# Embedding tower: gathers in units of 32 rows, z kept by column and sample, and a new order of the stages

### What is the reference?

```python
e = jnp.stack([tbl_0[ids[:, 0]], ..., tbl_49[ids[:, 49]]], axis=1)   # 512 x 50 x 16
gram = jnp.einsum('bid,bjd->bij', e, e)
z = gram[:, I, J]                                                    # 512 x 1225, I < J
h = jnp.concatenate([z, dense_ctx], axis=1)                          # 512 x 1241
h = jnp.maximum(h @ W_top1 + b_top1, 0.0)                            # 512 x 512
h = jnp.maximum(h @ W_top2 + b_top2, 0.0)                            # 512 x 256
y = h @ W_top3                                                       # 512 x 1
```

### What was edited?

- A gather brings 32 rows of each of four column groups (128 rows as before), and six gathers belong to one step; turning a step is twelve matmuls of 32x32.
- `gram` and `z` are laid out by column and sample. In the steps of chunks 1 and 2, ScalarE and VectorE write the high and low part straight from PSUM (`take`); `split_z` is gone.
- Steps 11 and 12 join `EARLY`.
- Masks are taken by pairs of fields.
- Two of the three middle tables are loaded at once into the space of `bd`, and `w1` is loaded ahead of the third.
- Chunks 3, 4 and 5 form one group of the second layer, and the stages have other places among the steps.

```diff
-BLOCKS = LOCALS * GATHERED // P
-assert LOCALS * GATHERED % P == 0
-GATHERS = BLOCKS * GROUPS
-
-
-def pieces_of(k):
-
-    at = k * STEP_ROWS
-    return [(j, at - j * P) for j in range(at // P, (at + STEP_ROWS - 1) // P + 1)]
-
-
-EARLY = range(1, 11)
+UNITS = STEP_ROWS // QUAD
+SIDES = P // QUAD
+HALVES = GROUPS // SIDES
+assert STEP_ROWS % QUAD == 0 and HALVES == 2
+PER_STEP_GATHERS = UNITS * HALVES
+GATHERS = STEPS * PER_STEP_GATHERS
+
+
+EARLY = range(1, 13)
...
-GROUPED = [[0], [1], [2], [3], [4, 5]]
+GROUPED = [[0], [1], [2], [3, 4, 5]]
...
-Z_PIECES = [slice(0, 32), slice(32, 80), slice(80, P)]
+HALF_SAMPLES = PER_STEP // 2
+assert all(len(CHUNKS[c]) == 4 and CHUNKS[c][0] % 4 == 0 for c in SPLIT)
+SPLIT_STEPS = {k: SPLIT.index(c) for c in SPLIT for k in CHUNKS[c]}
+
+
+def whole_steps(n):
+
+    return sum(k not in SPLIT_STEPS for k in range(n))
...
-        z = sb("z", [P, BATCH, K1])
-
-        qh = z[:, :, :].rearrange("p b k -> p (b k)").bitcast(u8)[:, 0:2 * PICKED * BATCH]
+        z = sb("z", [P, BATCH * K1])
...
-        z_hi = sb("z_hi", [P, P, K1], f32r)
-        z_lo = sb("z_lo", [P, P, K1], f32r)
+        z_hi = sb("z_hi", [P, len(SPLIT), K1, P], f32r)
+        z_lo = sb("z_lo", [P, len(SPLIT), K1, P], f32r)
...
         def pairs_at(k, b, part):
 
-            v = gram[part:part + QUAD, k % 2, b // 2, b % 2 * GROUPS * K1:(b % 2 + 1) * GROUPS * K1]
-            return v.rearrange("p (o c) -> p o c", c=K1)
+            v = gram_at(k, b // 2)[part:part + QUAD, :].rearrange("p (c s) -> p s c", c=K1)
+            return v[:, b % 2 * GROUPS:(b % 2 + 1) * GROUPS, :]
 
         def z_at(k, half):
 
-            at = k * PER_STEP + half * PER_STEP // 2
-            return z[:, at:at + PER_STEP // 2, :].rearrange("p s c -> p (s c)")
+            c = [k in chunk for chunk in CHUNKS].index(True)
+            at = ((k - CHUNKS[c][0]) * 2 + half) * HALF_SAMPLES
+            return z_of(c)[:, :, at:at + HALF_SAMPLES]
+
+        def z_of(c):
+
+            at = CHUNKS[c][0] * PER_STEP * K1
+            return z[:, at:at + samples(c) * K1].rearrange("p (c s) -> p c s", c=K1)
+
+        def split_at(part, k, half):
+
+            at = (2 * (k % 4) + half) * HALF_SAMPLES
+            return part[:, SPLIT_STEPS[k], :, at:at + HALF_SAMPLES]
+
+        def pairs_of(k, half):
+
+            return gram_at(k, half).rearrange("p (c s) -> p c s", c=K1)
...
-            for k in range(BLOCKS):
-                for o in range(GROUPS):
-                    n = k * GROUPS + o
-                    pool.indirect_dma_start(
-                        out=emb[:, k, o * DIM:(o + 1) * DIM], out_offset=None, in_=table[:, :],
-                        in_offset=bass.IndirectOffsetOnAxis(ap=rows[:, n:n + 1], axis=0)).then_inc(gathered[k], 16)
+            for k in range(STEPS):
+                for u in range(UNITS):
+                    for h in range(HALVES):
+                        n = (k * UNITS + u) * HALVES + h
+                        pool.indirect_dma_start(
+                            out=emb[:, k, u, h * DIM:(h + 1) * DIM], out_offset=None, in_=table[:, :],
+                            in_offset=bass.IndirectOffsetOnAxis(ap=rows[:, n:n + 1], axis=0)).then_inc(gathered[k], 16)
...
-            sp.dma_start(raw_mid(0), mids_in[:, 0, :, :]).then_inc(mids_here[0], 16)
+            for m in range(2):
+                sp.dma_start(raw_mid(m), mids_in[:, m, :, :]).then_inc(mids_here[m], 16)
...
             sp.wait_ge(lo_ready, 3)
-            for m in range(1, MIDS):
-                sp.dma_start(raw_mid(m), mids_in[:, m, :, :]).then_inc(mids_here[m], 16)
-            sp.wait_ge(mid_lo_ready, 3 * MIDS)
             for i, part in enumerate(PIECES):
                 sp.dma_start(w1[:, part, :], w1_in[:, part, :]).then_inc(w1_here[i], 16)
+            sp.wait_ge(mid_lo_ready, 3)
+            sp.dma_start(raw_mid(2), mids_in[:, 2, :, :]).then_inc(mids_here[2], 16)
...
-                parts = pieces_of(k)
-                for j, at in parts:
-                    pe.wait_ge(gathered[j], 16 * GROUPS)
-                    chosen = const[:, C_ID + at:C_ID + at + STEP_ROWS]
-                    mm = nc.tensor.matmul(tr[:, 0:STEP_ROWS], emb[:, j, :], chosen,
-                                          start=j == parts[0][0], stop=j == parts[-1][0])
+                pe.wait_ge(gathered[k], 16 * PER_STEP_GATHERS)
+                for u in range(UNITS):
+                    for q in range(SIDES):
+                        own = slice(QUAD * q, QUAD * (q + 1))
+                        mm = nc.tensor.matmul(tr[own, QUAD * u:QUAD * (u + 1)], emb[own, k, u, :],
+                                              const[own, C_ID + QUAD * q:C_ID + QUAD * (q + 1)], start=True, stop=True)
                 mm.then_inc(turned, 1)
...
-                    if k == 0:
-                        pe.wait_ge(z_lo_ready, len(Z_PIECES) * (SPLIT.index(c) + 1))
                     for part in PIECES:
                         if k == part.start and c == SPLIT[0]:
                             pe.wait_ge(w1_lo_ready, part.stop)
-                    nc.tensor.matmul(h1p[:, :], z_lo[:, :, k], w1_hi[:, k, :], start=k == 0, stop=False)
-                    nc.tensor.matmul(h1p[:, :], z_hi[:, :, k], w1_lo[:, k, :], start=False, stop=False)
-                    mm = nc.tensor.matmul(h1p[:, :], z_hi[:, :, k], w1_hi[:, k, :], start=False, stop=k == K1 - 1)
+                    of_hi, of_lo = [part[:, SPLIT.index(c), k, :] for part in (z_hi, z_lo)]
+                    nc.tensor.matmul(h1p[:, :], of_lo, w1_hi[:, k, :], start=k == 0, stop=False)
+                    nc.tensor.matmul(h1p[:, :], of_hi, w1_lo[:, k, :], start=False, stop=False)
+                    mm = nc.tensor.matmul(h1p[:, :], of_hi, w1_hi[:, k, :], start=False, stop=k == K1 - 1)
...
-            middle = {7: [(turn, 0)], 11: [(turn, 1)], 13: [(top1, 2, 12)], 14: [(top1, 3, 10)]}
-            after = {3: [(top1, 0, 0, 2)], 4: [(top1, 0, 2, 6)], 5: [(top1, 0, 6, 12)], 6: [(top1, 0, 12)],
-                     7: [(top2, 0)], 8: [(top1, 1, 0, 6)], 9: [(turn_y, 0), (top1, 1, 6, 12)], 10: [(top1, 1, 12)],
-                     11: [(top2, 1), (top1, 2, 0, 4)], 12: [(turn_y, 1), (top1, 2, 4, 12)],
-                     13: [(turn, 2), (top1, 3, 0, 6), (top2, 2), (top1, 3, 6, 10)],
-                     14: [(turn_y, 2), (turn, 3), (top1, 4), (start_with_bias,), (top2, 3), (turn, 4)],
-                     15: [(top1, 5), (turn_y, 3), (turn, 5), (top2, 4), (turn_y, 4)]}
+            middle = {8: [(turn, 0)], 12: [(turn, 1)], 13: [(top1, 2, 5, 8)], 14: [(turn, 2), (turn_y, 1), (top1, 3, 0, 2)],
+                      15: [(turn, 3), (top1, 4), (top2, 2)]}
+            after = {3: [(top1, 0, 0, 3)], 4: [(top1, 0, 3, 6)], 5: [(top1, 0, 6, 9)], 6: [(top1, 0, 9, 12)],
+                     7: [(top1, 0, 12)], 8: [(top1, 1, 0, 3)], 9: [(top2, 0), (top1, 1, 3, 6)], 10: [(top1, 1, 6, 9)],
+                     11: [(turn_y, 0), (top1, 1, 9)], 12: [(top1, 2, 0, 3), (top2, 1), (top1, 2, 3, 5)],
+                     13: [(top1, 2, 8)], 14: [(top1, 3, 2)],
+                     15: [(turn, 4), (start_with_bias,), (top1, 5), (turn_y, 2), (turn, 5), (top2, 3), (turn_y, 3)]}
...
+            def take(k):
+
+                act.wait_ge(gram_half, k + 1)
+                if k not in SPLIT_STEPS:
+                    nc.scalar.copy(z_at(k, 0), pairs_of(k, 0)).then_inc(z_a, 1)
+                    return
+                nc.scalar.copy(split_at(z_hi, k, 0), pairs_of(k, 0)).then_inc(z_hi_ready, 1)
+                act.wait_ge(gram_ready, k + 1)
+                nc.scalar.copy(split_at(z_hi, k, 1), pairs_of(k, 1)).then_inc(z_hi_ready, 1)
+
+            middle = {15: [(copy_h1, 4)]}
+            after = {3: [(split_w1, 0, 1, 2)], 4: [(split_w1, 3, 4, 5)], 5: [(split_w1, 6, 7, 8)],
+                     6: [(split_w1, 9, 10, 11, 12)], 7: [(copy_h1, 0)], 11: [(copy_h1, 1)], 13: [(copy_h1, 2)],
+                     14: [(copy_h1, 3)], 15: [(copy_h1, 5)]}
...
-            def mask(g):
-                dve.wait_ge(picked, g + 1)
+            def mask(pair):
+
+                g = 2 * pair
+                dve.wait_ge(picked, g + 2)
                 if g >= NMK:
                     dve.wait_ge(summed, g // PER - 1)
-                nc.vector.scalar_tensor_tensor(out=masked[:, g % NMK, :], in0=qh[:, 1, g, :],
-                                               scalar=const[:, C_H:C_H + 1], in1=pick[:, g % 4, :],
+                nc.vector.scalar_tensor_tensor(out=masked[:, g % NMK:g % NMK + 2, :], in0=qh[:, 1, g:g + 2, :],
+                                               scalar=const[:, C_H:C_H + 1], in1=pick[:, g % 4:g % 4 + 2, :],
                                                op0=ALU.is_equal, op1=ALU.mult).then_inc(masked_ready, 1)
...
-                if g >= 2:
-                    mask(g - 2)
+                if g % 2 and g >= 3:
+                    mask(g // 2 - 1)
...
+            def take(k):
+
+                if k not in SPLIT_STEPS:
```

(79 more changed lines are left out.)

### Where does the old version spend its time?

How to read it: one execution, slowest core, us unless ns; L and a number is a source line. 1 busy time by engine, 2 the same in 40 slices (tenths; PEclk the granted TensorE clock), 3 DMA queues, 4 the chain that set the end, 5 groups by cost and what they waited for, 6 DMA issues and landing times.

```text
span 171.5 us, 4040 instructions
## 1 busy us (share of the span) xinstructions
PE 135.3 (79%) x1638; PEld 97.3 (57%) x1638; DVE 100.4 (59%) x248; ACT 69.9 (41%) x147; POOL 100.3 (58%) x100
## 2 busy tenths in 40 slices
PE   0028698998899997879997769977869899694864
PEld 0024226555577855767875769955859755343421
DVE  3229899899999917946729983146240510716021
ACT  2236464594659608734629902054030401213010
POOL 2777787777878777777777777777776000000000
PEclk9999879999999999999999999999999999999699
DMA  5699999600000898000000001000010000000000
GB/s 127 176 346 371 383 317 307 240 13 4 6 10 6 276 427 294 12 12 10 11 6 8 10 6 12 6 12 6 6 12 6 6 0 0 6 0 0 4 0 0
DMA packets 8084, 14.79 MB, mean 86 GB/s; under 512 B 2817, under 2 KB 5505, under 8 KB 7682
## 3 DMA queue, kind: packets, MB, share of 16 engines
q1 hardware_dynamic: 4418, 12.85, 20.6%
q0 software_dynamic: 3072, 0.79, 4.7%
q10 hardware_dynamic: 576, 0.89, 1.7%
HBM read 14.49 MB, written 0.03 MB: 85 GB/s over the span
## 4 chain that ended last, share of the span: by engine, by line
PE 53%; DVE 25%; DMA 8%; ACT 6%; issue 4%; SPq 2%; DVEq 0%; ACTq 0%
PE h1p L452 11%; DVE bd L797 6%; DMA w<-in_tabs 5%; PE h1p L460 5%; PE gram L516 4%; PE gram L394 4%; PE h1p L461 4%; PE h1p L462 4%; PE gram L396 3%; DVE masked L725 3%; DVE onehot L743 3%; PE gram L452 3%; DVE w_lo L732 2%; DVE z_lo L853 2%; PE h2p L485 2%
## 5 line engine op out<-in xcount | busy, mean ns | idle before, releaser
L304 POOL DMA_INDIRECT emb<-in_table,rows x96 | 100.1, 1042 | 32.0 <-issue 28.9
L797 DVE TENSOR_SCALAR bd<-xt,const 128x200 f32<-128x200 f32 x90 | 23.5, 328 | 32.1 <-ACT xt L644 29.8
L379 PE MATMUL gram<-onehot,hi 128*128 128x512 f32 x23 | 11.9, 516 | 15.2 <-DVE onehot L743 14.6
L516 PE MATMUL gram<-bd,xt 128*32 128x80 f32 x512 | 16.5, 237 | 8.1 <-DVE bd L797 8.1
L452 PE MATMUL h1p<-w,z 128*128 128x512 f32 (+2 forms) x74 | 22.0, 618 | 0.9 <-ACT z L691 0.9
L644 ACT COPY xt<-tr 128x96 f32<-128x96 f32 x16 | 3.9, 241 | 45.1 <-PE tr L424 44.1
L725 DVE SCALAR_TENSOR_TENSOR masked<-z,const,gram 128x512 f32<-128x512 uint8 x26 | 19.0, 737 | 4.2 <-PE gram L370 3.2
L516 PEld LDWEIGHTS gram<-bd,xt 128*32 128x32 f32 x512 | 12.3, 112 | 11.2 <-DVE bd L797 10.3
L379 PEld LDWEIGHTS gram<-onehot,hi 128*128 128x128 f32 x23 | 5.0, 217 | 22.1 <-issue 13.3
L652 ACT ACTIVATE bd<-xt,const 128x200 f32<-128x200 f32 x38 | 15.2, 454 | 1.4
L521 PE MATMUL gram<-bd,xt 128*32 128x24 f32 (+1 forms) x512 | 14.6, 188 | 0.0
(11 more groups left out here) (88 smaller groups left out, 240.3 us busy)
## 6 DMA issues: line engine op xcount, KB each, us to landing
z<-scratch SPq DMA_DIRECT2D x3, 768.0 KB, 6.9
w<-in_mids SPq DMA_DIRECT2D x3, 768.0 KB, 6.5
emb<-in_table,rows POOLq DMA_INDIRECT x96, 2.4
w<-in_w SPq DMA_DIRECT2D x1, 1536.0 KB
w<-in_w SPq DMA_DIRECT2D x1, 1280.0 KB, 7.0
w<-in_tabs SPq DMA_DIRECT2D x1, 1024.0 KB, 9.1
w<-in_w SPq DMA_DIRECT2D x2, 512.0 KB, 4.0
w<-in_tabs SPq DMA_DIRECT2D x1, 896.0 KB, 7.0
```

What stands on the lines that cost most here:

```text
L304: pool.indirect_dma_start(out=emb[:, k, o * DIM:(o + 1) * DIM], out_offset=None, in_=table[:, :], in_offset=bass.IndirectOffsetOnAxis(ap=r ...
L379: nc.tensor.matmul(pick[:, g % 4, :], hi[:, g, :], onehot[:, g % NOH, :], start=True, stop=False)
L516: nc.tensor.matmul(pairs_at(k, b, QUAD * t)[:, :, 0:SET], xt[:, k, b, SET * t:SET * t + QUAD], moving[:, :, SET * t:SET * (t + 1)], start= ...
L797: cp = nc.vector.tensor_scalar(bd[:, k % NBD, o, :, :], xt[:, k, :, 0:FIELDS], const[:, C_MASK + o:C_MASK + o + 1], None, ALU.mult)
```

### What were the times without the change?

| what | before |
|---|---|
| median of 3 runs | 174.19 us (172.78 to 177.21) |
| the profiled execution, its own time | 173.31 us |
| the profiled execution, span in the trace | 171.5 us |
| TensorE busy | 135.3 us (79%) |
| TensorE weight loads | 97.3 us (57%) |
| VectorE busy | 100.4 us (59%) |
| ScalarE busy | 69.9 us (41%) |
| GpSimd busy | 100.3 us (58%) |
| chain that ended last | TensorE 53%, VectorE 25%, DMA 8%, ScalarE 6%, issue 4% |

### What happened to the run time?

New time over old: 0.9091, so faster.

The changed kernel takes 158.06 us (median, 157.26 to 158.6) against 174.3 us for the kernel before: a ratio of 0.9091 with a 95% interval of 0.9011 to 0.9171. The profiled execution took 158.6 us, with a span of 156.8 us in place of 171.5. The times here are medians of all executions of a kernel; ratios, and figures given "without the longest", leave out the executions that took over 1.5% longer than the kernel's shortest.

The account below looks back on a forecast made before the run. From about 70 us TensorE was taken as almost unbroken, held up mainly by VectorE, which sets the pace while rows are picked. Terms of about 10 us, less about 2 us at a gather, left 8 us: 166 us, range 161 to 172.

Parts of the forecast that it names:

- The step that failed: TensorE's 8.1 us in eight waits for spread operand bd: only two waits, steps 11 and 12, go, about 3.5 us.
- Spreading two more steps ahead: Spreading steps 11 and 12 ahead takes away two of TensorE's waits of up to 2.2 us, about 3.5 us.
- Splitting z step by step: TensorE's two waits for z_lo, 2.9 us, become nearly empty, a gain of 2.5 us.
- The contiguous weights: Contiguous z weights give and take almost nothing, as matmuls follow each other at the same distance whichever weights they load.
- The masks by pairs: While rows are picked, VectorE sets the pace; thirteen double masks in place of twenty-six save about 2 us.
- The second-layer group: One second-layer group fewer saves 1.9 us of TensorE, plus its row of results.
- The wait for a gather at step 12: TensorE, turning step 12 before it multiplies step 11, probably stands there for about 2 us, a loss.

### Why was the prediction wrong?

The prediction gave 166 us, a gain of 8 us; the measured time was 158.06 us, a gain of 16.2 us. The direction was right and half of the gain was missed.

**The main cause** is the new order of the stages in the last four steps, together with the second-layer group that it saves. With only the stages of steps 12 to 15 and the groups put back to their old places, the changed kernel took 167.38 us in place of 158.06: 9.3 us more. In the traces, behind step 12's product, TensorE then stood idle for 4.5 us more and worked for 4.5 us more, of which about 1.9 are the second-layer group and about 2.7 a low clock. The shortest execution with the late stages in their old places, at a mean granted clock of 0.990 against 0.959 in the traced one, still took 165.51 us. With all stages and groups put back the kernel took 169.57 us, 11.5 us more. The other parts are smaller: ten steps spread ahead in place of twelve cost 2.4 us, z laid out by sample 3.8 us, and one mask for each field in place of one for two 2.8 us; the first and the last of these are only a little above the scatter. These overlap and need not add up to the gain. The turning by twelve small matmuls, the split straight from PSUM and the order of the loads were not put back in any run.

**The step that failed** is the one that turned the waits for the spread operand into a gain. The prediction let the change take away "two of the waits of up to 2.2 us", those of the two steps that are now spread ahead, and left the waits of steps 13, 14 and 15 in place, because these steps are still spread late. They had waited for 0.73, 0.56 and 2.22 us. All three went. A wait can go without its operand coming earlier, when other work lies in between. Between the turn of step 15 and its product the kernel before had nothing but the wait; the changed kernel has about 6 us of first- and second-layer work there, and no wait for the operand. The diff showed this in the new entries of `middle` for steps 13 to 15, and the prediction priced nothing of them but the saved second-layer group; put back with that group, the late places cost 9.3 us.

**The clock** was missing as well. In the kernel before, TensorE stood for 2.22 us ahead of step 15's product, and from 160.1 to 163.5 us its clock was granted at 0.5, the level of 1.2 GHz, just while the first layer of the last chunk ran (stretch, then busy us and count of TensorE, its weight loads, VectorE, ScalarE and GpSimd, granted clock, DMA share, GB/s):

```profile
160.10:163.50 3.40, 3.40 (x28) 1.44 (x24) 0.00 (x0) 0.00 (x0) 0.00 (x0) 0.50 0.00 0
```

In the changed kernel the clock stayed at 1.00 from 100 us to the end, but it was granted at 0.51 from 74.8 to 78.2 us, behind waits of 1.6 us and less. Over the whole span the mean granted clock is 0.980 before and 0.978 after: the low stretch moved, and these two traces do not show that the clock is a part of the gain. With the late stages in their old places there was a low stretch of 6.8 us, from 151.4 to 158.2 us, which began in a wait of 2.09 us; with all stages in their old places the same eight second-layer matmuls took 3.62 us in place of 1.99 at the end of a wait of 2.28 us. The Trainium skill, "TensorE: Matmul & The Clock Gate", section "HAM oscillation — how this bites in real kernels", says that a wait for data between groups of matmuls can drop the clock, so that the next group starts at half rate; those eight matmuls agree. The waits in its case are of about 3 to 5 us, longer than the 2.28 us here.

**Spreading two more steps ahead** was put at 3.5 us, for the waits of two steps. In the trace of the kernel before, those of steps 11 and 12 were 0.97 and 1.69 us, 2.7 us together, so the term was too large from the start. Alone on the kernel before, spreading them took both waits away, but 1.9 us came back as a wait for a gather; it was worth 2.4 us by the medians (174.56 to 172.15) and 1.5 us by the ratio of 0.9911 (0.9836 to 0.9986). Its removal from the changed kernel cost 2.4 us. The mechanism was right and the size too large by a third or more.

**Splitting z step by step** was to leave the two waits for `z_lo` nearly empty, 2.5 us. They are gone; the trace of the kernel before had 2.9 us of them. This held, as a reading of the two traces; no run isolated it.

**The contiguous weights** were to "give and take almost nothing", because the matmuls follow each other at the same distance whichever weights they load. That was wrong. Strided, a weight load takes 354 ns, and the split matmuls follow each other at 0.26 us; contiguous, 188 ns and 0.23 us. The trace of the kernel before had both: 0.26 us for its split matmuls, and 0.23 us for the last one-hot matmuls, whose weights are contiguous and load in 188 ns. With z by sample the kernel took 3.8 us more; in the traces the pieces of the split first layer took 2.8 us longer. The Trainium skill, "SBUF — State Buffer", section "Door 1: The DMA port swizzle", says that accesses which leave a 16-byte line pay a penalty; a step of 13 floats leaves it each time, and the load times agree. The same section of the Trainium skill says that access to PSUM that is not contiguous slows matmuls down significantly. Here the columns that a product writes went from runs of ten neighbours to 16 floats apart, and a product of 80 columns took 240 ns on average against 237, so these traces do not show it.

**The masks by pairs** were to save 2 us because VectorE sets the pace while the rows are picked. It does not: VectorE had 2.4 us less work in masks and the first product still started at 66.9 us against 66.8, and with single masks put back it started at 67.3. The chain of waits named VectorE in that stretch, but in the changed kernel TensorE was busy there for 14.3 of 16 us and then 11.0 of 12, so the saved time became waiting. The pairs may have helped in a place that the prediction did not look at. With single masks the gathers were slower while the rows were picked (1163 ns against 1072 each), the wait for a gather grew from 0.8 to 2.4 us, and the kernel took 2.8 us more. The gather itself came only 0.9 us later, though, so it is not shown that the slower gathers cost all of this.

**The second-layer group**, put at 1.9 us, is in the late order's 9.3 us and was not isolated. **The wait for a gather at step 12** was put at about 2 us; it came where it was expected and took 0.8 us.

### What carries over to other kernels?

When an engine works through a fixed order, look for what lies between the instruction that starts a chain on other engines and the one that needs its end; moving independent work into that gap removes the wait without making anything faster. Read every entry of a new order in this way, not only the part of a change that has a name. A wait of TensorE may cost more than its length, because work behind it may run at half clock: look at the granted clock behind each long wait before you price it, and at the whole span, as a low stretch that is gone in one place may have come in another.

### What did the runs show of the hardware?

The clock fell in several traces behind waits of TensorE of 2.1 to 2.4 us, and not behind every one: with ten steps spread ahead, a wait of 2.1 us was followed by work at full clock. In the changed kernel it fell at 74.8 us, with no wait above 1.6 us in the 40 us ahead of that. Which waits bring it down is open. The price of one low stretch of 3.4 us was 1.6 us where it could be seen on the same instructions (3.62 against 1.99 us).

A mask of VectorE and a gather of GpSimd have no data in common, and still the number of masks changed the pace of the gathers: 1072 ns a gather with thirteen masks of 1,024 elements, 1163 ns with twenty-six of 512, in the same stretch, from 33 to 60 us, of kernels that differ in nothing else. The other traces agree: 1062 to 1079 ns with thirteen masks, 1161 and 1174 ns with twenty-six. Which resource they share was not tried.

The chain that ended last changed from 53% TensorE to 51% GpSimd, though TensorE stands only 0.8 us for a gather in the changed kernel:

```profile
POOL 51%; PE 26%; issue 16%; DMA 3%; ACT 2%; DVE 1%
```

From that one short wait the chain follows the gathers back to the start. Its share says where the chain runs, and not what a faster gather would bring: ten steps spread ahead removed the wait, and the kernel was 2.4 us slower.
